# Two transformer layers on one core: the first layer's value products in one piece of 512 columns, every second step

**Profile.** How to read it: one execution, slowest core, us unless ns; L and a number is a source line. 1 busy time by engine, 2 the same in 40 slices (tenths; PEclk the granted TensorE clock), 3 DMA queues, 4 the chain that set the end, 5 groups by cost and what they waited for, 6 DMA issues and landing times.

```text
span 1374.7 us, 21178 instructions
## 1 busy us (share of the span) xinstructions
PE 1254.0 (91%) x7792; PEld 642.9 (47%) x7792; DVE 870.3 (63%) x1796; ACT 814.9 (59%) x1800; POOL 105.9 (8%) x169
## 2 busy tenths in 40 slices
PE   2899999988798899999999999999989999997996
PEld 1334444444354354545445655355646455354554
DVE  3788889735463567665766676566667756552572
ACT  0177768756656666775776566666546655662561
POOL 5110111111121000000000000000000000000000
PEclk9999999989999999999999999999999999998799
DMA  5304042033200000000000000000000000000000
GB/s 123 85 2 97 3 98 56 22 77 70 44 3 2 1 1 1 1 1 0 1 0 1 1 1 1 0 9 1 1 1 1 0 9 0 1 9 0 1 1 8
DMA packets 14413, 25.29 MB, mean 18 GB/s; under 512 B 2280, under 2 KB 6376, under 8 KB 13800
## 3 DMA queue, kind: packets, MB, share of 16 engines
q1 hardware_dynamic: 12840, 22.12, 7.3%
q0 software_dynamic: 1472, 1.82, 0.5%
HBM read 7.85 MB, written 1.05 MB: 6 GB/s over the span
## 4 chain that ended last, share of the span: by engine, by line
PE 76%; DVE 8%; ACT 8%; issue 3%; DMA 3%; SPq 1%; POOL 0%; ACTq 0%; DVEq 0%; POOLq 0%
PE ps_a L863 13%; PE ps_o L902 13%; PE ps_b L876 9%; PE ps_g L695 8%; PE ps_g L767 5%; PE ps_o L841 4%; PE ps_b L885 4%; PE ps_g L784 3%; PE ps_g L703 3%; PE ps_b L804 3%; PE ps_g L709 3%; PE ps_a L821 2%; ACT p_t L959 2%; DVE neg L1208 2%; DMA q<-few_rows 2%
## 5 line engine op out<-in xcount | busy, mean ns | idle before, releaser
L959 ACT ACTIVATE p_t<-ps_a 128x512 f32<-128x512 f32 (+1 forms) x384 | 207.8, 594 | 122.9 <-PE ps_a L821 119.8
L1002 ACT ACTIVATE p_t<-ps_b 128x512 f32<-128x512 f32 x256 | 139.0, 597 | 165.9 <-PE ps_b L876 165.9
L1219 DVE TENSOR_REDUCE neg_max<-ps_a 128x2 f32<-128x1024 f32 (+1 forms) x192 | 206.9, 1078 | 43.0 <-PE ps_a L863 42.8
L902 PE MATMUL ps_o<-p_t,v 128*64 128x512 f32 x768 | 206.2, 617 | 2.4 <-DVE o_t L1268 2.4
L863 PE MATMUL ps_a<-k,q 64*128 64x512 f32 (+1 forms) x1024 | 200.6, 490 | 1.2 <-ACT p L982 0.7
L982 ACT ACTIVATE p<-ps_a,neg_max 128x512 f32<-128x512 f32 x256 | 173.5, 688 | 3.3 <-DVE neg_max L1219 1.7
L876 PEld LDWEIGHTS ps_b<-ident,p 128*128 128x128 f32 x1024 | 110.2, 141 | 98.3 <-issue 68.9
L876 PE MATMUL ps_b<-ident,p 128*128 128x128 f32 x1024 | 140.2, 280 | 0.0
L841 PE MATMUL ps_o<-p_t,v 128*32 128x256 f32 x1536 | 128.0, 407 | 7.2 <-issue 6.5
L863 PEld LDWEIGHTS ps_a<-k,q 64*128 64x128 f32 x1024 | 77.2, 191 | 105.9 <-issue 85.7
L695 PE MATMUL ps_g<-h_t,w 128*128 128x512 f32 x216 | 120.1, 639 | 6.1 <-ACT h_t L1037 3.3
(11 more groups left out here) (99 smaller groups left out, 1562.7 us busy)
## 6 DMA issues: line engine op xcount, KB each, us to landing
q<-q_parts SPq DMA_DIRECT2D x32, 256.0 KB
k<-k_parts SPq DMA_DIRECT2D x16, 256.0 KB, 6.5
w<-wimg_dram SPq DMA_DIRECT2D x2, 1088.0 KB, 9.0
w<-wimg_dram SPq DMA_DIRECT2D x2, 1024.0 KB, 9.3
k<-k_parts SPq DMA_DIRECT2D x16, 77.0 KB, 4.9
xs<-x_dram POOLq DMA_DIRECT2D x4, 256.0 KB, 4.1
out_dram<-xs SPq DMA_DIRECT2D x4, 256.0 KB, 2.2
w<-wimg_dram SPq DMA_DIRECT2D x1, 836.0 KB, 6.6
```

Of the source, the lines that this page charges most:

```text
L902: last = pe.matmul(ps_o[row:row + 64, :], v1[:, at % NV, kt, row:row + 64], p_t[:, 2 * (at % 2) + e, kt, :], start=kt == 0, stop=kt == til ...
L959: act.activation(p_t[0:kn, m % NPT, 2 * pp + e, :], ps_a[0:kn, n % 3, :], ACT.Exp).then_inc(exp0_done[e], 1)
L1002: act.activation(p_t[:, 2 * (at % 2) + half, :, cols], ps_b[:, half, :].rearrange("k (n q) -> k n q", n=4), ACT.Copy).then_inc(pt_copied, 1)
L1219: dve.tensor_reduce(neg_max[:, n % NR, :, 0:tu], ps_a[:, banks, 0:tu * nk].rearrange("q e (t k) -> q e t k", t=tu), AX.X, ALU.max, negate= ...
```

**Timings so far.**

| | before |
|---|---|
| time, median of 3 (lowest to highest) | 1375.85 us (1375.08 to 1376.18) |
| profiled execution: time, span | 1376.51 us, 1374.7 us |
| mean granted TensorE clock | 0.97 |
| busy PE / DVE / ACT | 1254.0 / 870.3 / 814.9 us |
| stretch in which the first layer's value products run | 72.7 to 459.0 us |

**Reference program.**

```python
# layer 0 (16 heads of 8), cut to the attention that the change touches
q = (q_in @ wq.T + bq).reshape(b, -1, HEADS, HD).transpose(0, 2, 1, 3)
k = (kv_in @ wk.T + bk).reshape(b, -1, HEADS, HD).transpose(0, 2, 1, 3)
v = (kv_in @ wv.T + bv).reshape(b, -1, HEADS, HD).transpose(0, 2, 1, 3)
scores = jnp.einsum('bhqd,bhkd->bhqk', q, k) * HD ** (-0.5)
p = jax.nn.softmax(scores, axis=-1)
o = jnp.einsum('bhqk,bhkd->bhqd', p, v)
o = o.transpose(0, 2, 1, 3).reshape(b, -1, WIDTH)
...
h = _layernorm(x, ln1_g, ln1_b);  x = x + _mha(h, h, ...)
h = _layernorm(x, ln2_g, ln2_b);  x = x + _mha(h, context, ...)
h = _layernorm(x, ln3_g, ln3_b);  x = x + gelu(h @ w1.T + b1) @ w2.T + b2
# layer 1: the same order, 16 heads of 64, gated MLP
```

**Change tried.** The value product of a slice, eight matmul calls of 256 columns in two consecutive steps, becomes four calls of 512 columns in the first of these steps. The next step then has no value product. The semaphore counts one per slice in place of two. The table of steps is the same.

```diff
 def values0_at(g):
...
     for r in range(FIRST_1):
-        for half in range(2):
-            i = g - T0[r] - 3 - half
-            if 0 <= i < steps0(r) and i % 2 == 0:
-                g4, rest = divmod(i, group_steps(r))
-                found.append((r, g4, rest // 2, half))
+        i = g - T0[r] - 3
+        if 0 <= i < steps0(r) and i % 2 == 0:
+            g4, rest = divmod(i, group_steps(r))
+            found.append((r, g4, rest // 2))
     return found
...
-            def values0(r, g4, kt, half):
+            def values0(r, g4, kt):
...
-                cols = slice(256 * half, 256 * half + 256)
                 for j in range(4):
-                    last = pe.matmul(ps_o[32 * j:32 * j + 32, cols], v0[:, r % 2, kt, 4 * g4 + j, :],
-                                     p_t[:, n % NPT, j, cols], start=kt == 0 and half == 0,
-                                     stop=kt == key_tiles(r) - 1, skip_group_check=True)
+                    last = pe.matmul(ps_o[32 * j:32 * j + 32, :], v0[:, r % 2, kt, 4 * g4 + j, :],
+                                     p_t[:, n % NPT, j, :], start=kt == 0, stop=kt == key_tiles(r) - 1)
                 last.then_inc(values0_done, 1)
...
-                    act.wait_ge(values0_done, 2 * (m - NPT + 1))
+                    act.wait_ge(values0_done, m - NPT + 1)
...
-                act.wait_ge(values0_done, 2 * (slice_index(r, g4, 0) + key_tiles(r)))
+                act.wait_ge(values0_done, slice_index(r, g4, 0) + key_tiles(r))
```

More of the change, by code:

```diff
@@ L541, in wait_values0 @@
         def wait_values0(eng, r):
-            eng.wait_ge(values0_done, 2 * slice_index(r, 3, key_tiles(r) - 1) + 2)
+            eng.wait_ge(values0_done, slice_index(r, 3, key_tiles(r) - 1) + 1)
         def wait_exponents(eng, r):
@@ L823, in exponent_scores @@
                                   scores_t_ready[e], 1)
-            def values0(r, g4, kt, half):
+            def values0(r, g4, kt):
                 n = slice_index(r, g4, kt)
[L828 to L838, removed]
-                cols = slice(256 * half, 256 * half + 256)
+                if kt == 0 and g4 == 0:
+                    wait_taken(pe, ("v", r, 0))
+                    if r >= NQ:
+                        pe.wait_ge(v0_cleared, 2 * (r % 2) + 2)
+                if kt == 0 and group_index(r, g4) > 0:
+                    pe.wait_ge(o_ext_copied, group_index(r, g4))
+                for e in range(2):
+                    pe.wait_ge(exp0_done[e], first_step0(r) + group_steps(r) * g4 + 2 * kt + 2)
                 for j in range(4):
-                    last = pe.matmul(ps_o[32 * j:32 * j + 32, cols], v0[:, r % 2, kt, 4 * g4 + j, :],
-                                     p_t[:, n % NPT, j, cols], start=kt == 0 and half == 0,
-                                     stop=kt == key_tiles(r) - 1, skip_group_check=True)
+                    last = pe.matmul(ps_o[32 * j:32 * j + 32, :], v0[:, r % 2, kt, 4 * g4 + j, :],
+                                     p_t[:, n % NPT, j, :], start=kt == 0, stop=kt == key_tiles(r) - 1)
                 last.then_inc(values0_done, 1)
@@ L924, in _ @@
                     product(job)
-                for r, g4, kt, half in values0_at(g):
-                    values0(r, g4, kt, half)
+                for r, g4, kt in values0_at(g):
+                    values0(r, g4, kt)
                 if values_at(g):
```

**Effect.** New time over old: 1.0064, so slower.

The changed kernel takes 1380.97 us (median of 9 runs, 1379.04 to 1389.62), the kernel before, timed beside it, 1373.73 us (median of 9, 1370.70 to 1376.18). The ratio is 1.0064 with a 95% interval of 1.0044 to 1.0084: slower by about 0.6%. The profiled execution of the changed kernel is its slowest one, 1389.62 us, so its span is 13.1 us above the one before where the medians differ by 7.2 us.

A forecast was written before the change was run, and what follows sets the result against it. TensorE was taken to bound the touched first-layer stretch, with VectorE nearly full. Waits of 48 x 0.24 us (11.5) less gains of 48 x 0.17 us (8.2) gave about 3 us slower: 1379 us, range 1365 to 1389 us.

The forecast's parts named there:

- the sign: Whole kernel: slower, chance 0.48, against 0.30 for faster and 0.22 for the same.
- the place: First layer, after a step without values and without a job: TensorE waits for a bank, 0.24 us more per pair.
- TensorE sets the pace in the touched stretch, with VectorE nearly as full: First layer, 72.7 to 459.0 us, 192 steps: TensorE takes 1.23 us a step, VectorE about 0.61 us a tile.
- The whole form saves 0.17 us of TensorE's time per slice: First layer's value products: a slice falls from 1.14 to about 0.97 us, at most 16 us over 96 slices.
- A bare pair grows by 0.24 us, from 2.46 to 2.7 us: First layer, two steps without jobs: the wait makes the pair 0.24 us longer, 11.5 us over 48 pairs.
- the wait: In the step after a short one, the second tile waits some 0.4 us for its bank, with 0.97 us of values behind.
- The bank that is waited for is VectorE's: After a bare short step: the next step's second tile needs the bank of VectorE's first tile, read at 1.14 us.
- About half of the short steps have a job, and there the wait is covered: First layer: jobs of some 0.66 us in half of the 96 short steps, 48, cover the wait.
- There the 0.17 us are kept: Short steps with a job: 0.17 us gained in each of 48, 8.2 us in all.
- The sum, 3 us on 1375.85 us, so 1379 us: Whole kernel: 11.5 us of waits less 8.2 us of gain, about 3 us slower.
- 8.2 us of gain: First layer, 48 slices whose short step has a job: 0.17 us saved in each.
- 11.5 us of waits: First layer, 48 pairs whose short step has no job: 0.24 us lost in each.

**Why the prediction was right on the sign and the place, and too small in size.**

The main cause: one set of 512 columns every second step leaves a step of 0.66 us between two sets. In that time a score bank can't be written, read and given back, which takes 1.28 us. Where the short step has no other work (a bare step), TensorE waits for the bank that VectorE reads, and a pair of steps without other work takes 2.94 us in place of 2.51 us. In the two traces, 44 pairs whose short step is bare cost 15.6 us, 39 whose short step has a job (a projection, a transpose or a piece of the MLP) give back 2.8 us, and 12 in which the clock was lower in one trace or both give 1.7 us: 11.1 of the 11.2 us by which the second layer starts later. That is one execution of each kernel, and the changed one's is its slowest of nine; the median time went from 1373.73 to 1380.97 us, 7.2 us, ratio 1.0064 (1.0044 to 1.0084).

- *TensorE sets the pace in the touched stretch, with VectorE nearly as full.* Right for most bare steps, and not for the rest. Before, a step of 1.23 us has no gap on TensorE, and VectorE reads a tile each 0.61 us. With the reads of VectorE and ScalarE cut short in the kernel before, a pair without jobs fell only from 2.51 to 2.46 us. But the kernel took 1347.14 us in place of 1374.38 us, and 20 us of that came between the first and the last exponent scores, so in other steps the readers held TensorE up before the change too.
- *The whole form saves 0.17 us of TensorE's time per slice (128 keys of four heads).* Near in size, wrong in its reason. By the rows two sets of 256 columns take 0.57 us each from their start to the next scores, and a set of 512 columns 1.00 us (0.97 us had been taken): 0.14 us. The prediction put it down to half as many matmuls. With the two halves of 256 columns one behind the other in one step, sixteen instructions took 1.07 us, the same as eight of 512 columns, and the bare pair took the same 2.94 us. What costs is a second set of value products with score products before and behind it, whatever the width of its calls. On this the Trainium skill, page "TensorEngine Tiling (Array Packing)", section "Key Properties", says that changing the tiling mode drains TensorE. The rows agree as far as they go: scores use 64 rows by 128 columns, values 128 rows by 32 columns, and one set alone is 0.64 us where two in a row are 1.07 us and not 1.28 us. No run here tells a drain from another fixed cost of a change. The Trainium skill's page "Perfetto Trace Analysis", section "Matmuls", says that "Larger matmuls are more efficient than smaller matmuls, when possible"; between 256 and 512 columns of a value product the measurement shows no difference.
- *A bare pair grows by 0.24 us, from 2.46 to 2.7 us.* This is the term that was too small: it measured 0.43 us, from 2.51 to 2.94 us, in the median of pairs without any job, and 0.35 us in the mean of all 44 whose short step is bare. The step that was mis-sized is the wait. The prediction took some 0.4 us for it, though its own rows, a read that ends at 1.14 us and a short step of 0.66 us, give 0.48 us. The bank came back only at 1.28 us, 0.13 us after VectorE had gone on to the second tile, so the wait was 0.62 us. Behind it stand another 0.66 us of scores and 1.00 us of values: 0.66 + 0.62 + 0.66 + 1.00 = 2.94 us.
- *The bank that is waited for is VectorE's.* Right for the changed kernel. Its second exponent product starts 0.34 us after the maxima product on the same half of the rows, which had waited for VectorE, and not on a wait for ScalarE. But ScalarE's bank, which the prediction did not count, is nearly as late. With the maxima read over a quarter of the columns, so that VectorE's bank came back at 0.88 us, a bare pair still took 2.90 us, and the row at the wait then named ScalarE: the second exponent scores went at 1.49 us and the values at 1.91 us, against 1.94 us in the changed kernel. With both reads cut short the pair fell to 2.54 us. ScalarE's read alone was not cut short.
- *About half of the short steps have a job, and there the wait is covered.* Right. Behind 50 of the 96 slices stands a step with a job. With whole sets only there the kernel took 1368.12 us beside 1371.92 us (ratio 0.9978, 0.9953 to 1.0002), and with whole sets only before a step without a job 1392.18 us (ratio 1.0140, 1.0111 to 1.0169).
- *There the 0.17 us are kept.* Only in part: 0.18 us in 22 pairs of the self-attention stretch (4.1 us), and a loss of 0.08 us in the 17 other pairs at full clock (1.3 us). That loss lies in 11 of them whose other step has a job as well, which grew by 0.14 us each. Why they grew was not tried.
- *The sum, 3 us on 1375.85 us, so 1379 us.* The time fell into the range, but the loss was 7.2 us by the medians, more than twice the forecast. That the time came within 2 us of 1379 us is in part luck: the kernel before, timed beside it, took 1373.73 us and not the 1375.85 us that the sum began with. Both terms erred the same way: 8.2 us of gain were forecast and 2.8 us measured in the two traces (1.7 us more in the pairs at a lower clock), and 11.5 us of waits were forecast and 15.6 us measured.

With both reads cut short, the changed placement was expected to win by 5 to 15 us, and it did not: 1347.94 us against 1347.14 us for the split one. Its executions had the higher clock, and over 84 pairs at full clock in both traces it was 6.4 us slower. The bank's way from the start of the scores to its return was then still 0.88 us, more than the short step's 0.66 us, so a bare pair took 2.54 us against 2.46 us.

**What to carry to other kernels.**

Work that is moved into every second step shortens the other step, and with three banks for two tiles a step, as here, each step must still last about as long as the slowest bank takes to be written, read and given back. Work that fills such a step is not an overhead to be packed away but the cover of another engine's latency. Before merging two halves, look which step loses one and whether it has other work: here merging only where it has turned a loss of 0.6% into a time that is no worse (ratio 0.9978, 0.9953 to 1.0002); that it is better was not shown. When two engines read from rotating banks, write down when each bank's return lets the next work start, since a wait that falls just short of the longest is not seen in the trace and comes out when that one is cured: here it held the pair at 2.90 us.

**What the runs showed of the hardware.**

- Two sets of float32 value products of 256 columns, four heads in four column groups, take 1.07 us one behind the other, and so does one set of 512 columns, with half the instructions. A set of 256 columns between score products is 0.64 us.
- From the start of a score product of 512 columns to the start of VectorE's read it is 0.54 us, whether the read is 0.69 us long (512 columns) or 0.29 us (128 columns). TensorE's next use of the bank came 0.13 us after VectorE had gone on to its next tile. Shortening a reader takes away only its own part of the bank's way.
- Score products of two heads, in two halves of the rows, start within 0.05 us of each other and keep TensorE 0.33 to 0.34 us together.
